# First attention of a four-layer Flamingo kernel: every second head pair's products write the other partition half and the other bank

## The edit

The products of head pairs with an odd number now write their upper-row head to the lower 64 partitions and their lower-row head to the upper 64. The two banks of `K0` no longer hold the two sequences, but the even and the odd head pairs. The loops are reordered, so that two pairs of one sequence follow each other. ScalarE's copy follows the new order of columns, and the rows of the output projection's weights are rotated by 64 on the host for odd pairs.

```diff
-                    for b in range(2):
-                        for c in range(8):
-                            for h in halves():
-                                i = pe.matmul(K0[h, b * 512 + c * 64:b * 512 + c * 64 + 64],
-                                              v0[1 - p][h, b * 512 + c * 64:b * 512 + c * 64 + 64],
-                                              pt0[h, c * P + b * 64:c * P + b * 64 + 64], start=True, stop=True)
+                    for c in range(0, 8, 2):
+                        for b in range(2):
+                            for d in (c, c + 1):
+                                for h2, h in enumerate(halves()):
+                                    at = d % 2 * 512 + d // 2 * P + b * 64
+                                    i = pe.matmul(K0[halves()[(h2 + d) % 2], at:at + 64],
+                                                  v0[1 - p][h, b * 512 + d * 64:b * 512 + d * 64 + 64],
+                                                  pt0[h, d * P + b * 64:d * P + b * 64 + 64], start=True, stop=True)
                     i.then_inc(sem["heads_summed"], 1)
...
-                    act.activation(ot0.rearrange("p (c b q) -> p b c q", c=8, b=2),
-                                   K0.rearrange("p (b c q) -> p b c q", b=2, c=8),
+                    act.activation(ot0.rearrange("p (c odd x) -> p odd c x", c=4, odd=2),
+                                   K0.rearrange("p (odd c x) -> p odd c x", odd=2, c=4),
                                    ACT.Copy).then_inc(sem["heads_ready"], 1)
...
+    turned = chunks(f["L0_xattn_Wu"]).copy()
+    turned[:, 1::2] = np.roll(turned[:, 1::2], 64, axis=0)
...
-        "wa0": ... u=chunks(f["L0_xattn_Wu"]),
+        "wa0": ... u=turned,
```

More of the change, by code:

```diff
@@ L2852, in arrays_of @@
         "ctx_t": np.ascontiguousarray(f["ctx_1024"].reshape(B * S, D).T),
-        "wa0": fill(WA0, NWA0, q=f["L0_xattn_Wq"], k=f["L0_xattn_Wk"], v=f["L0_xattn_Wv"].reshape(D, 8, 2, 64).transpose(0, 2, 1, 3), u=chunks(f["L0_xattn_Wu"]),
+        "wa0": fill(WA0, NWA0, q=f["L0_xattn_Wq"], k=f["L0_xattn_Wk"], v=f["L0_xattn_Wv"].reshape(D, 8, 2, 64).transpose(0, 2, 1, 3), u=turned,
                     bv=np.repeat(f["L0_xattn_bv"].reshape(8, 2, 64).transpose(1, 0, 2).reshape(2, 512), 64, axis=0)),
```

## The computation

```python
def _L0_xattn_ref(q, k, v, Wq, bq, Wk, bk, Wv, bv, Wu, bu):
    ...
    scores = jnp.einsum('bhqd,bhkd->bhqk', qh, kh) / jnp.sqrt(jnp.asarray(HK, qh.dtype))
    attn = jax.nn.softmax(scores, axis=-1)
    out = jnp.einsum('bhqk,bhkd->bhqd', attn, vh)
    merged = out.transpose(0, 2, 1, 3).reshape(B, S, HEADS * HV)
    return merged @ Wu + bu
...
x = x + jnp.tanh(g_xattn[0]) * _L0_xattn_ref(_layernorm(x, axis=-1), ctx_1024, ctx_1024, ...)
```

## Baseline

| what | before |
|---|---|
| median of 3 runs | 2461.88 us (2459.32 to 2462.0) |
| profiled execution's own time | 2466.38 us |
| span of the profile | 2464.5 us |
| TensorE matmul busy | 1900.4 us, 77% |
| VectorE busy | 1315.7 us, 53% |
| ScalarE busy | 829.3 us, 34% |
| GpSimd busy | 1000.4 us, 41% |
| TensorE on the chain that ended last | 45% |
| mean granted TensorE clock | 0.87 |

### Profiler output for the unedited kernel

One profiled execution on the slowest core, in us unless ns is written; L12 is line 12 of the kernel. 1 busy time (PEld: TensorE's weight loads), 2 busy tenths in 40 slices (PEclk: granted clock), 3 DMA queues, 4 the chain that ended last, 5 costly groups with the idle time before them and its releaser, 6 DMA issues.

```text
span 2464.5 us, 47592 instructions
## 1 busy us (share of the span) xinstructions
PE 1900.4 (77%) x17388; PEld 1353.8 (55%) x17388; DVE 1315.7 (53%) x3105; ACT 829.3 (34%) x1436; POOL 1000.4 (41%) x1630
## 2 busy tenths in 40 slices
PE   5899999976704988678945888984998858887691
PEld 4777777765703666546833333331555536666591
DVE  5655555541165666433488466662666666665211
ACT  2222222221202555312212777761222234444240
POOL 0334444453273566610240245542011165776324
PEclk9999989986955999899976999995999968988796
DMA  9600000012563000022623777741000000000472
GB/s 316 195 2 6 9 9 11 11 49 75 146 47 22 2 6 11 16 96 66 198 79 97 300 290 299 295 185 34 5 0 0 0 1 1 8 9 12 125 205 82
DMA packets 126627, 204.50 MB, mean 83 GB/s; under 512 B 24160, under 2 KB 107104, under 8 KB 121568
## 3 DMA queue, kind: packets, MB, share of 16 engines
q1 hardware_dynamic: 108880, 147.68, 17.1%
q0 software_dynamic: 17408, 53.84, 9.0%
q10 hardware_dynamic: 144, 0.34, 0.0%
HBM read 157.26 MB, written 44.56 MB: 82 GB/s over the span
## 4 chain that ended last, share of the span: by engine, by line
PE 45%; issue 18%; DVE 13%; POOL 13%; DMA 5%; ACT 4%; SPq 1%; POOLq 0%; DVEq 0%; ACTq 0%
PE ps L2089 4%; DMA slab<-pos_d 3%; PE ps L2056 3%; PE ps L1087 3%; PE ps L2069 3%; PE ps L621 2%; POOL slab L2262 2%; POOL arena L1319 2%; PE ps L702 2%; PE ps L671 2%; PE ps L640 2%; PE ps L1523 2%; PE ps L631 2%; PE ps L1079 2%; POOL slab L2267 2%
## 5 line engine op out<-in xcount | busy, mean ns | idle before, releaser
L399 PE MATMUL ps<-const_sb,xns_sb 128*128 128x128 f32 x160 | 39.3, 358 | 177.6 <-POOLq L2284 137.4
L1523 PE MATMUL ps<-slab,arena 128*32 128x320 f32 x2048 | 167.7, 460 | 4.3 <-ACT slab L1609 4.3
L1319 POOL TENSOR_TENSOR arena<-arena,rs_sb 128x1024 f32<-128x1024 f32 x64 | 121.6, 1899 | 116.6 <-DVE rs_sb L1267 105.4
L1609 ACT ACTIVATE slab<-slab,const_sb 128x2560 f32<-128x2560 f32 x64 | 155.2, 2427 | 28.2 <-DMA slab<-pos_d 28.1
L2437 ACT ACTIVATE arena<-ps 128x512 f32<-128x512 f32 (+1 forms) x104 | 62.0, 597 | 264.6 <-PE ps L2374 264.6
L2384 PEld LDWEIGHTS ps<-slab,arena 128*128 128x128 f32 (+1 forms) x832 | 105.6, 193 | 79.3 <-DVE arena L2474 45.1
L1087 PE MATMUL ps<-wsa_sb,const_sb 128*128 128x256 f32 x512 | 137.7, 415 | 0.0
L2245 POOL DMA_INDIRECT slab<-in_experts,wrow_sb x48 | 45.0, 938 | 227.2 <-PE ps L2089 152.9
L2384 PE MATMUL ps<-slab,arena 128*128 128x128 f32 (+1 forms) x832 | 110.4, 279 | 33.2 <-DVE arena L2474 33.2
L1079 PE MATMUL ps<-const_sb,arena 128*128 128x128 f32 x512 | 77.9, 301 | 68.2 <-POOL arena L1319 67.5
L2474 DVE TENSOR_TENSOR arena<-arena,ps 128x512 f32<-128x512 f32 (+1 forms) x104 | 70.7, 687 | 108.7 <-ACT arena L2437 107.1
(11 more groups left out here) (330 smaller groups left out, 4788.7 us busy)
## 6 DMA issues: line engine op xcount, KB each, us to landing
slab<-pos_d SPq DMA_DIRECT2D x32, 2560.0 KB, 9.7
regions<-zeros_sb SPq DMA_DIRECT2D x1, 19456.0 KB, 71.6
slab<-in_experts POOLq DMA_DIRECT2D x16, 578.0 KB, 4.2
arena<-regions SPq DMA_DIRECT2D x48, 128.0 KB, 4.4
regions<-slab SPq DMA_DIRECT2D x48, 128.0 KB
slots_x<-zeros_sb SPq DMA_DIRECT2D x1, 3072.0 KB, 27.2
slab<-in_wa SPq DMA_DIRECT2D x1, 2304.0 KB, 14.2
ctx_sb<-in_ctx_t SPq DMA_DIRECT2D x1, 2048.0 KB, 18.7
```

What stands on the lines that cost most here:

```text
L1319: pool.tensor_tensor(e, e, rs_sb[:, (2 + t % 2) * H:(3 + t % 2) * H].unsqueeze(2).broadcast_to([P, H, S]), ALU.mult).then_inc(sem["probs_r ...
L1523: i = pe.matmul(GATHERED[2 * kind + s][32 * a:32 * a + 32, :], kvw[u % 2][:, at:at + 32], hat[u % 3][:, h * NK * S:(h + 1) * NK * S], star ...
L1609: act.activation(h, h, ACT.Abs, scale=PLACE_SCALE, bias=const("minus_key")).then_inc(sem["distances_ready"], 1)
```

## Expected

The prediction took TensorE to lead the first attention, with the products on the pace-setting chain. 23 tiles x 0.92 = 21 us, less 1 us for the first tiles, gave 2461.9 - 20 = 2442 us, range 2433 to 2455 us.

## Measured

About level: a run takes 0.41% less time than it did.

The changed kernel takes 2451.69 us (median of 5 runs, 2446.98 to 2455.43) against 2461.86 us before: a ratio of 0.9959, 95% interval 0.9944 to 0.9973. It is 10 us faster. The forecast was 20 us faster, 2442 us, with a range of 2433 to 2455 us; the time lies inside, near the slow end.

A forecast was written before the change was run, and what follows sets the result against it.

The forecast's parts named there:

- The products at the pace of the scores: First attention, TensorE: with the scores' four targets, products fall from 2.08 to 1.16 us per 128-token tile, 0.92 us less.
- The gain outside the waiting steps: First attention: products lie on the pace-setting chain, so 23 of 32 tiles gain 0.92 us each, 21 us.
- The waits for the layer norm: Nine places where TensorE waits for GpSimd's layer norm, 5.7 us in all: shorter products only lengthen the wait, no gain.
- The forecast sum: Whole kernel: 23 x 0.92 = 21 us gained, 1 us perhaps kept by first tiles waiting for loads, some 20 us less.
- the chain: First attention: products end, VectorE evicts the values, the next query projection waits for that; most waits move ahead too.

## Looking back

### Why the prediction was right in direction and too large in size

- **The products at the pace of the scores.** The forecast was 2.08 to 1.16 us because the scores, matmuls of the same size, reach that by writing all four combinations of row half and output half. This held to the hundredth: 1.16 us. With the bank changed but the halves left as they were, the products stayed at 2.08 us, so crossing to the other half is needed; whether the bank is needed too was not tried. The Trainium skill, page "TensorEngine Tiling (Array Packing)", section "Tiling Modes", says that 64x64 tiling makes four tiles that load weights and multiply in parallel; the traces agree, since products that use two of the four take 2.08 us and products that use all four 1.16 us.

- **The gain outside the waiting steps.** The forecast was that products on the chain pass their 0.92 us on to the end in 23 of the 32 tiles, 21 us. Twenty-one of these gave 0.66 to 0.97 us each, 18.7 us together, so this step held. The two others gave 2.6 us each, 3.3 us more together than forecast, because TensorE ran at a clock of 1.00 in them instead of 0.91. They stand right behind a step with router logits (every fourth step, seven in all, runs the router's 32 matmuls of 8 columns behind the transpose of the layer norm), and no step of the prediction has this gain; in the three kernels with products at 1.16 us two or three of six such steps ran at 1.00, in the four with 2.08 us one in all. Why is open. That everything outside the router steps came to 23.6 us is owed to these two.

- **The waits for the layer norm: the step that failed.** The prediction said that where TensorE waits after the products for GpSimd's layer norm, "a shorter product phase only lengthens the wait", and counted these nine steps as zero. Two of them are early ones, and they lost 0.7 us together. The other seven are the steps with router logits. In most of them the wait did lengthen by the 0.92 us saved (0.60 to 1.51 us), and the transpose behind it came no earlier. But the longer wait was not free. In six of these steps the granted clock of both kernels is still full, 1.00, from the products to the transpose; in the stretch behind it, up to the end of the logits, it was 0.67 to 0.84 before the change and 0.51 to 0.67 after, where 0.50 is the lower level of 1.2 GHz. A row of the changed kernel from the transpose to the end of the logits, and the same stretch before (start and end, length, busy time, granted clock, DMA share, GB/s):

```profile
215.51:222.71 7.20, 7.20 (x35) 0.57 0.05 18
```

```profile
220.48:225.46 4.98, 4.98 (x36) 0.84 0.08 26
```

- **The main cause of the missing half.** The seven steps with router logits lost 12.7 us together instead of zero: six went from 118.3 to 127.9 us, the seventh from 18.1 to 21.1 us. 23.6 - 12.7 = 10.9 us, which is the measured gain. That the wait does this, by way of the clock, was shown from both sides. With the products run a second time in those steps, only to fill the wait, the kernel took 2438 us instead of 2452, though one step of six stayed at 21.1 us. With the logits put ahead of the waiting transpose, so that nothing waits ahead of them, five of six steps took 17.8 us instead of 20.8 to 22.9 us, the sixth 16.3 us, and the kernel 2422 us. And the kernel before, its products untouched, ran four of six such steps at a clock of 0.76 to 0.77 when its wait was stretched to 1.3 us, and five of six at 1.7 us, against one of six as it was and two of six with the bank alone changed. The wait is not the only thing that lowers the clock: with the logits put first it fell in five of the six groups of logits as well, to between 0.67 and 0.93 over a stretch without a gap. The Trainium skill, page "TensorE: Matmul & The Clock Gate", Part 1, says that the clock is set by how busy the array has been of late; the traces agree, in that the clock fell earlier behind the longer wait (0.84 to 0.57 in the rows above).

- **What stays open.** In the kernel before, a stretched wait of 1.7 us, longer than the changed kernel's 1.51 us, cost 14 to 16.5 us over the runs, of which 7 x 1.07 = 7.5 us are the added wait itself. That leaves 0.9 to 1.3 us of clock a step, where the changed kernel lost 12.7 / 7 = 1.8 us in its profiled run. With fast products, taking the wait away brought all six steps back; with the products at 2.08 us a longer wait was enough in many steps. Whether the shorter products ahead of a wait add to its effect was not separated.

- **The size of the miss.** The forecast sum was 23 x 0.92 - 1 = 20 us. With the term for the seven router steps at -12.7 us instead of 0 it would be 7.5 us. The measured 10 us come out with the 3.3 us that the two steps behind router steps gave beyond the forecast. So the pace, the chain and the direction were right, the term for the waits was wrong, and a gain that was not forecast happened to hide a part of it.

### What to carry to other kernels

Small matmuls of 64 by 64 should go round all four combinations of row half and output half; where the output layout forbids it, swap halves for every second pair and rotate the weights of the next projection to match. When a phase ahead of a wait is shortened, price the lengthened wait by the granted clock of what comes behind it, not by zero; here that was a row of 32 matmuls of 8 columns. The cheap cure is to move work that is ready ahead of the wait: with the router's logits moved ahead of it, that was worth about 30 us beside the 10 of the change itself.

### What the runs showed of the hardware that was not expected

- More work made the kernel faster: 64 products more in each of the seven steps with router logits, and 2438 us instead of 2452; TensorE mostly stood still 0.58 us instead of 1.51 us ahead of the logits.
- The clock was low while TensorE's records had no gap: over the 7.20 us from the transpose to the end of the logits it was busy all the time, at 0.57. It fell without a wait ahead of the logits too: with the logits put first it was 0.69 over 5.47 us, busy throughout. A full busy column does not mean a full clock.
- The same steps of an untouched stage can differ within one execution: one of six steps with router logits in the kernel before took 21.37 us at a clock of 0.76, the others 19.1 to 19.5 us at 0.82. Its wait was also the longest, 0.88 us. But with the bank alone changed, which altered no wait there, two other steps took 21.07 us, and that one 19.72. This may be a part of why runs of one kernel spread by some 10 us; no run shows it.
